# First attention in blocks of 64 queries by 96 keys, two side by side, with the rows of maxima on ScalarE's queue

**Profile.** The page is one execution under the profiler, slowest core; times in us unless marked ns, Lnnn a source line. Parts: engine busy times, 40 slices in busy tenths (PEclk is TensorE's granted clock), DMA queues, the critical chain, the costliest instruction groups (busy, mean ns, idle before and its releaser), DMA issues. The chain is left out here.

```text
span 1057.9 us, 23047 instructions
## 1 busy us (share of the span) xinstructions
PE 889.9 (84%) x9284; PEld 294.0 (28%) x9288; DVE 772.4 (73%) x1003; ACT 659.7 (62%) x1320; POOL 79.1 (7%) x261
## 2 busy tenths in 40 slices
PE   3646666764779999999999999999999999887988
PEld 1324444642211111111111111111111111126457
DVE  5512221774579999999999999999999999206753
ACT  2312222544003888888888888888888888984320
POOL 6111110222000000000000000000000000002000
PEclk9655555886555999999999999999999999998999
DMA  3321100003310000000000000000000000010001
GB/s 100 97 82 50 31 6 5 16 8 97 98 44 1 2 2 1 1 2 1 2 1 1 2 1 2 1 1 2 1 1 2 1 1 1 1 51 2 0 11 30
DMA packets 22954, 20.10 MB, mean 19 GB/s; under 512 B 4340, under 2 KB 22260, under 8 KB 22836
## 3 DMA queue, kind: packets, MB, share of 16 engines
q1 hardware_dynamic: 22848, 18.64, 6.3%
HBM read 4.55 MB, written 1.05 MB: 5 GB/s over the span
## 5 line engine op out<-in xcount | busy, mean ns | idle before, releaser
L1199 DVE TENSOR_REDUCE rawmax<-ps 128x1 f32<-128x1024 f32 x512 | 602.8, 1219 | 43.2 <-PE ps L639 39.0
L957 ACT ACTIVATE QA<-ps 128x512 f32<-128x512 f32 x1024 | 529.0, 624 | 79.6 <-PE ps L660 76.8
L639 PE MATMUL ps<-KA,QA 51*128 51x512 bf16 x1024 | 324.7, 403 | 44.4 <-DMA QA<-big 17.6
L660 PE MATMUL ps<-QA,KA 54*128 54x512 bf16 x1024 | 336.7, 387 | 3.6 <-ACT QA L957 1.5
L671 PE MATMUL ps<-QA,vflat 128*9 128x512 f32 x2048 | 268.5, 596 | 3.4 <-ACT QA L957 1.3
L639 PEld LDWEIGHTS ps<-KA,QA 51*128 51x128 bf16 x1024 | 59.8, 95 | 375.3 <-DVE rawmax L1199 322.0
L660 PEld LDWEIGHTS ps<-QA,KA 54*128 54x128 bf16 x1024 | 73.9, 93 | 106.3 <-ACT QA L957 101.6
L557 PE MATMUL ps<-KA,vflat 32*9 32x64 f32 (+1 forms) x2048 | 40.5, 295 | 25.4 <-issue 19.9
L1100 DVE TENSOR_REDUCE rawmax<-ps 128x16 f32<-128x1024 f32 x16 | 19.6, 1225 | 46.4 <-PE ps L517 44.9
L1414 POOL TENSOR_TENSOR minus_max<-zero,rowmax 128x16 f32<-128x16 f32 x16 | 3.6, 223 | 632.9 <-DVE rowmax L1209 632.9
L671 PEld LDWEIGHTS ps<-QA,vflat 128*9 128x9 f32 x2048 | 30.4, 88 | 65.2 <-issue 50.4
(11 more groups left out here) (151 smaller groups left out, 667.1 us busy)
## 6 DMA issues: line engine op xcount, KB each, us to landing
QA<-big SPq DMA_DIRECT2D x96, 64.0 KB
KA<-big SPq DMA_DIRECT2D x72, 64.0 KB
KA<-big SPq DMA_DIRECT2D x24, 66.0 KB
X<-in_x SPq DMA_DIRECT2D x4, 256.0 KB, 3.8
QA<-mrow SPq DMA_DIRECT2D x64, 3.0 KB
out<-X SPq DMA_DIRECT2D x4, 256.0 KB, 2.3
QA<-mrow SPq DMA_DIRECT2D x32, 6.0 KB
KA<-in_ones SPq DMA_DIRECT2D x4, 97.5 KB
```

The source lines that it names most:

```text
L639: mm = pe.matmul(ps[:, 2 * (k % 2) + i, :], QA1[r0:r0 + ROWS_A, j, q0:q0 + P], KA1[r0:r0 + ROWS_A, j, k0:k0 + CHUNK], start=True, stop=True)
L660: pe.matmul(ps[:, ring_bank(r), :], KA1[r0:r0 + ROWS_B, j, PAD + kt * P:PAD + (kt + 1) * P], QA1[r0:r0 + ROWS_B, j, q0:q0 + CHUNK], start= ...
L957: act.activation(PR1[:, (kt % 4) * HG + hh, :], ps[:, ring_bank(r), :], ACT.Exp, scale=HD ** 0.5)\
L1199: v.tensor_reduce(rawmax[:, u % 2, col:col + 1], ps[:, 2 * (k % 2):2 * (k % 2) + 2, :], AX.XY, ALU.max)\
```

**Old kernel.**

- time, median of 3 runs: 1057.03 us (1056.04 to 1059.55)
- the profiled execution: 1059.65 us, span 1057.9 us
- granted TensorE clock, mean of the span: 0.871
- TensorE matmul busy: 889.9 us (84%), 9284 instructions
- TensorE weight load busy: 294.0 us (28%), 9288 instructions
- VectorE busy: 772.4 us (73%)
- ScalarE busy: 659.7 us (62%)
- GpSimd busy: 79.1 us (7%)

**Reference program.**

```python
# L0_attn_x has the shape (1, 2048, 128); 16 heads of 8; WINDOW = 32
xn = (x - mu) * rsqrt(var + 1e-5) * gamma + beta
q, k, v = split(xn @ w_qkv.T)                      # each (1, 16, 2048, 8)
scores = einsum('bhqd,bhkd->bhqk', q, k) / sqrt(8)
band = abs(idx[:, None] - idx[None, :]) <= WINDOW // 2
scores = where(band, scores, -inf)
attn = softmax(scores, axis=-1)
out = einsum('bhqk,bhkd->bhqd', attn, v)           # back to (1, 2048, 128)
x = x + (residual + out @ w_out.T)                 # residual: the normalised input
# then: gated feed-forward; attention over all 2048 tokens; 16 experts, 4 for each token
```

**Change tried.** Score blocks become 64 by 96, so that a set of 16 heads has two blocks a head instead of four, and it is made in two halves of 8 heads (`e`), each in its own pair of banks for the maxima. The mask is a bfloat16 tile that GpSimd copies from a float32 one. The sums of values come in two blocks of 64 keys. TensorE turns the rows of maxima first in each step, into the free end of bank 6, and the second half of the scores waits for ScalarE's copy of them. The rows go out by ScalarE's own DMA queue, and SyncE's queue keeps only the bulk transfers. VectorE reduces twice a step, ScalarE takes two exponentials a step. The diff, cut:

```diff
-BW, KB = 2 * HALF + 32, P // 32
+BK = 64
+BW = BK + 2 * HALF
...
+        turned_rows = ps[0:48, 6, JH * BW:CHUNK].bitcast(BF16)[:, 0:P]
...
-            weight(maskB[:, :, :], a["maskB"], w2_in)
+            for par in range(2):
+                weight(maskf[BK * par:BK * par + BK, :], a["maskA"][0:BK, 0:BW], mask_in)
...
-            first_parts(0, 0)
-            first_parts(0, 1)
-            first_parts(1, 1)
-            first_max_rows([0])
-            first_parts(1, 0)
-            first_max_rows([1, 2])
-            first_parts(2, 1)
-            first_max_rows([3])
-            first_parts(2, 0)
-            first_max_rows([4, 5])
-            first_parts(3, 1)
-            first_max_rows([6, 7])
-            first_parts(3, 0)
-            first_max_rows(range(8, NT))
+            for c in range(NC):
+                first_parts(c, 1)
+                first_parts(c, 0)
...
             def band_masks(bank):
-                for q in range(KB):
+                for s in range(2):
                     for par in range(2):
                         r0 = 64 * par
-                        pe.matmul(ps[32 * q:32 * q + 32, bank + par, :].rearrange("p (j n) -> p j n", j=HJ),
-                                  maskB[r0:r0 + 64, 0, r0:r0 + 32],
-                                  identb[r0:r0 + 64, r0:r0 + 64].unsqueeze(1).to_broadcast([64, HJ, BW]),
+                        pe.matmul(ps[BK * s:BK * s + BK, bank + par, 0:JH * BW].rearrange("p (j n) -> p j n", j=JH),
+                                  identb[r0:r0 + BK, r0:r0 + BK],
+                                  band_mask[r0:r0 + BK, :].unsqueeze(1).to_broadcast([BK, JH, BW]),
                                   start=True, stop=False, skip_group_check=True)
-            def reach(kb):
-                low = 32 * kb - HALF
+            def reach(m):
+                low = BK * m - HALF
                 return low, max(low, 0), min(low + BW, T)
-            def a_band(i):
-                c = min(i * P + P + HALF - 1, T - 1) // CHUNK
-                pe.wait_ge(k_in[c], 16 * 2 * NPAIR)
-                pe.wait_ge(q_in[i // TPC], 16 * 2 * NPAIR)
+            def a_band(i, e):
+                if e == 0:
+                    c = min(i * P + P + HALF - 1, T - 1) // CHUNK
+                    pe.wait_ge(k_in[c], 16 * 2 * NPAIR)
+                    pe.wait_ge(q_in[i // TPC], 16 * 2 * NPAIR)
                 if i >= 1:
-                    pe.wait_ge(a_read[0], i)
-                band_masks(0)
-                for j in range(HJ):
-                    for q in range(KB):
+                    pe.wait_ge(a_read[0], 2 * i - 1 + e)
+                    if e == 1:
+                        pe.wait_ge(mrow_ready[0], i)
+                bank = 6 * e
+                band_masks(bank)
+                for jj in range(JH):
+                    for s in range(2):
                         for par in range(2):
-                            r0, c0 = 64 * par, i * P + 32 * q
-                            mm = pe.matmul(ps[32 * q:32 * q + 32, par, BW * j:BW * (j + 1)],
-                                           QA0[r0:r0 + ROWS_A, j, c0:c0 + 32], KA0[r0:r0 + ROWS_A, j, c0:c0 + BW],
+                            r0, c0 = 64 * par, i * P + BK * s
+                            mm = pe.matmul(ps[BK * s:BK * s + BK, bank + par, BW * jj:BW * (jj + 1)],
+                                           QA0[r0:r0 + ROWS_A, JH * e + jj, c0:c0 + BK],
+                                           KA0[r0:r0 + ROWS_A, JH * e + jj, c0:c0 + BW],
                                            start=False, stop=True, skip_group_check=True)
                 mm.then_inc(a_made[0], 1)
-            def b_band(i):
-                c = min(i * P + P + HALF - 1, T - 1) // CHUNK
-                pe.wait_ge(q_in[c], 16 * 2 * NPAIR)
-                for t in range(0 if i == 0 else i + 1, min(i + 2, NT)):
-                    pe.wait_ge(band_rows_in[t % 2], 32 * (t // 2 + 1))
-                if i >= 1:
-                    pe.wait_ge(exp_done, i)
+            def b_band(i, e):
+                if e == 0:
+                    c = min(i * P + P + HALF - 1, T - 1) // CHUNK
+                    pe.wait_ge(q_in[c], 16 * 2 * NPAIR)
+                    for t in range(0 if i == 0 else i + 1, min(i + 2, NT)):
+                        pe.wait_ge(band_rows_in[t % 2], 32 * (t // 2 + 1))
+                if i + e >= 1:
+                    pe.wait_ge(exp_done, 2 * i + e)
                 band_masks(2)
-                for j in range(HJ):
-                    for q in range(KB):
-                        low, q0, q1 = reach(KB * i + q)
+                for jj in range(JH):
+                    for s in range(2):
+                        low, q0, q1 = reach(2 * i + s)
                         for par in range(2):
-                            r0, k0 = 64 * par, PAD + i * P + 32 * q
-                            mm = pe.matmul(ps[32 * q:32 * q + 32, 2 + par, BW * j + q0 - low:BW * j + q1 - low],
-                                           KA0[r0:r0 + ROWS_B, j, k0:k0 + 32], QA0[r0:r0 + ROWS_B, j, q0:q1],
+                            r0, k0 = 64 * par, PAD + i * P + BK * s
+                            mm = pe.matmul(ps[BK * s:BK * s + BK, 2 + par, BW * jj + q0 - low:BW * jj + q1 - low],
+                                           KA0[r0:r0 + ROWS_B, JH * e + jj, k0:k0 + BK],
+                                           QA0[r0:r0 + ROWS_B, JH * e + jj, q0:q1],
                                            start=False, stop=True, skip_group_check=True)
                 mm.then_inc(b_made[0], 1)
-            def band_sums(i, later):
-                if later:
-                    pe.wait_ge(pv_done[0], 2 * i + 1)
-                else:
-                    pe.wait_ge(exp_done, i + 1)
-                    if i >= 1:
-                        pe.wait_ge(o_kept[0], i)
+            def band_sums(i):
+                pe.wait_ge(exp_done, 2 * i + 2)
+                if i >= 1:
+                    pe.wait_ge(o_kept[0], i)
                 for g in range(G):
                     for hh in range(HG):
                         h = HG * g + hh
-                        for odd in range(2):
-                            q = 2 * later + odd
-                            low, q0, q1 = reach(KB * i + q)
-                            c0 = g * P + later * BW
-                            mm = pe.matmul(ps[32 * hh:32 * hh + VC, 4 + odd, c0 + q0 - low:c0 + q1 - low],
-                                           V[32 * q:32 * q + 32, i, h, :],
-                                           PR0[32 * q:32 * q + 32, i % 4, h % 2,
-                                               h // 2 * BW + q0 - low:h // 2 * BW + q1 - low],
+                        par, e, jj = h % 2, h // 2 // JH, h // 2 % JH
+                        for s in range(2):
+                            low, q0, q1 = reach(2 * i + s)
+                            mm = pe.matmul(ps[32 * hh:32 * hh + VC, 4 + s, g * BW + q0 - low:g * BW + q1 - low],
+                                           V[BK * s:BK * s + BK, i, h, :],
+                                           PR0[BK * s:BK * s + BK, i % 4, e, par, jj * BW + q0 - low:jj * BW + q1 - low],
                                            start=True, stop=True, skip_group_check=True)
                 mm.then_inc(pv_done[0], 1)
             def turn_band(i):
                 pe.wait_ge(mparts_ready[0], i + 1)
-                if i >= 2:
-                    pe.wait_ge(mrow_ready[0], i - 1)
-                pe.transpose(ps[:, 6 + i % 2, :].bitcast(BF16)[0:48, 0:P], mparts[:, 0:48],
-                             identb[:, :]).then_inc(mt_made[0], 1)
+                pe.transpose(turned_rows, mparts[:, 0:48], identb[:, :]).then_inc(mt_made[0], 1)
             for i in range(NT + BAND_SUM_LAG):
-                if i < NT:
-                    a_band(i)
-                if i >= BAND_SUM_LAG:
-                    band_sums(i - BAND_SUM_LAG, 0)
                 if 0 <= i - ROWS_LAG < NT:
                     turn_band(i - ROWS_LAG)
+                if i < NT:
+                    a_band(i, 0)
+                    a_band(i, 1)
+                if 0 <= i - BAND_LAG < NT:
+                    b_band(i - BAND_LAG, 0)
                 if i >= BAND_SUM_LAG:
-                    band_sums(i - BAND_SUM_LAG, 1)
+                    band_sums(i - BAND_SUM_LAG)
                 if 0 <= i - BAND_LAG < NT:
-                    b_band(i - BAND_LAG)
+                    b_band(i - BAND_LAG, 1)
...
-                act.activation(mrow0[:, i % 2, :], ps[:, 6 + i % 2, :].bitcast(BF16)[0:48, 0:P], ACT.Copy)\
-                   .then_inc(mrow_ready[0], 1)
+                act.activation(mrow0[:, i % 2, :], turned_rows, ACT.Copy).then_inc(mrow_ready[0], 1)
+                act.wait_ge(mrow_ready[0], i + 1)
+                for par in range(2):
+                    act.dma_start(QA0[64 * par + ROW_MAX:64 * par + ROW_MAX + 3, :, i * P:(i + 1) * P],
```

(88 more changed lines are left out.)

**Predicted.** The prediction took TensorE's instruction rate to bound the first attention. 16 score steps saving 2.7 us each (43 us, less some early), three draining steps about 2 each and most of an 8.2 us wait made 45 us: 1012 us, 80% range 995 to 1033.

**Effect.** New time over old: 0.9528, so faster.

The changed kernel takes 1008.35 us (median of 4 runs, 1004.52 to 1009.42) beside 1057.42 us for the kernel before: 0.9528 of it, 95% interval 0.9498 to 0.9558, or 49 us less. The profiled execution has a span of 1007.6 us.

What follows compares the result with a forecast made beforehand.

Steps and rivals of the forecast that it cites:

- a limit on the rate of instructions: First attention, TensorE: about 31 ns for each matmul with its weight load; 145 matmuls a step would take 4.5 us.
- the likeliest case: First attention after the change: 5.5 us a step in place of 8.2, and a time of 1012 us.
- the other reading: First attention, TensorE: a 1.6 us stall with every 254 instructions; 6.5 us a step, about 1030 us; no separate chance given.
- streams of 4.1: First attention, TensorE: the longer products, fewer of them side by side, were estimated at 4.1 us at the low clock.
- The loop through ScalarE: First attention: scores, sums, copies, exponential and row copy with hand-overs, about 5.4 us; 5.5 us a step was taken.
- three draining ones: Draining steps of the first attention: three of them save about 2 us each.
- an early wait of 8.2 us: First attention: one wait for rows of maxima behind the bulk transfers, 8.2 us, which should mostly go.
- the fear: First attention: rows sharing transfer engines with bulk cost 8.2 us in each of ten steps, about 1096 us; slower 0.04.

**Why the prediction was right.**

**What bounded the kernel: right, and the main cause.** The prediction read TensorE's pauses in the first attention as a limit on the rate of instructions, about 31 ns for a matmul with its weight load, and not as arithmetic. The runs show it, and this is the main cause of the gain. The time fell from 1057.42 to 1008.35 us when a step of 128 tokens went from 273 matmuls to 145. With everything else of the change kept and the products only cut in halves, so that a step has 273 again, the kernel took 1060.62 us, 1.0006 of the kernel before (0.9988 to 1.0023). With 209 a step it took 1028.36 us. Over ten steps in the middle of the stage:

| kernel | matmuls a step | at 31 ns, us | measured step, us |
|---|---|---|---|
| changed | 145 | 4.5 | 4.8 |
| changed, scores split | 209 | 6.5 | 6.4 |
| changed, all split | 273 | 8.5 | 8.4 |
| before | 273 | 8.5 | 8.0 |

The matmul and its weight load are counted together; no run separates them. The rival was that the new order (the transposition first in each step), the halves and the queues made the difference. With the old number of instructions they make none on balance: they keep 3.7 us in the first five steps and lose 5.1 us in the rest. In the changed kernel itself the number of instructions isn't the only limit left: in the ten middle steps TensorE stood 3.8 us with "issue" and 7.7 us for ScalarE and GpSimd.

**That a limit on rate is no fixed stall: right in the likeliest case.** The prediction had priced the other reading, 1.6 us for every 254 instructions whatever runs between, at 6.5 us a step and 1030 us. (It doesn't say how 6.5 comes about: 145 matmuls would bring 1.8 us of stall, which gives 5.9 us on top of its streams of 4.1 and 7.3 on top of its loop of 5.5.) In the changed kernel the pauses come at the same 126 or 127 matmuls, or at two and four times that number, but between 105 and 114 us they are only 0.15 to 0.49 us long, where TensorE had worked longer or waited for other engines meanwhile. So the supply goes on while TensorE works or waits, and only what is short at the end of a block is seen as a pause.

**The loop through ScalarE: too long.** The prediction took 5.5 us a step, because it summed a loop of scores, sums, copies, exponential and row copy to 5.4 us. The ten middle steps took 4.8 us on average, and one without a pause for instructions 4.1 us. The terms that were mis-sized: the sums of values took 0.96 us in place of 1.3, a score half with its masks about 0.5 in place of 0.7, two copies 0.65 from the first start to the last end (103.37 to 104.02) in place of 0.9. The first two were priced at the low clock, which these steps didn't have: the granted clock was 0.50 before and 0.83 on average from 74 to 114 us after. Over the three steps from 100.98 to 114.42 us a step is 4.48 us, which is the 145 x 31 ns = 4.5 us that the prediction had given for instructions alone. Its estimate of 4.1 us for the streams at the low clock was too small: a step that ran almost wholly at that clock took 4.8 us with TensorE busy nearly throughout.

**The sum: right by two errors of opposite sign.** It forecast 1012 us from 2.7 us saved in each of 16 steps, less something at the start, and 2 us in each of three draining ones: 43 and 6 us, with most of an early wait of 8.2 us on top, and it took 45 us without working out what comes off. The first five steps saved 1.6 us each (30.0 to 22.2 us in all), the next ten 3.2 each (80.1 to 48.0), the drain 8.8 us. The steps that were to be cut "less" were cut much less: the first three even grew by 4.8 us in all, since TensorE turns the maxima first and waits for GpSimd's split of them (2.8 to 3.1 us at 47.68, 52.19 and 56.70), while the two after them lost 12.6 us, with the wait of 8.2 us for rows gone. The others were cut more than forecast. That the total came within 4 us of the forecast is luck in so far as these errors cancel. All 48.7 us passed to the end one for one, as forecast.

**The rows of maxima on ScalarE's queue: the fear didn't come true.** The strongest way to a slower kernel was that they would wait behind bulk transfers on the shared engines. They didn't hold the kernel up: in the changed kernel's first attention none of TensorE's waits names the transfer of these rows. With the rows put back on SyncE's queue the changed kernel took 1021.89 us, 0.9638 of the kernel before where the changed kernel has 0.9528, so the queue is worth about 1.1%, 12 us. The same move alone in the kernel before was worth 0.5%, 1052.92 us (0.9922 to 0.9973). It may be worth more beside short steps, since these sooner need the next chunk of operands, which in the shared queue waits for rows of maxima not yet made; the two intervals lie close together, and no run isolates this reason.

The Trainium skill's "Trainium Kernel Development and Optimization", section "Key Constraints", says that queues of several engines run on the same 16 DMA engines and that issuing from several only saves the sequencer's issue time. Here it did more: taking the rows out of SyncE's fixed order was worth about 12 us (0.9528 of the kernel before in place of 0.9638).

**What to carry to other kernels.**

Where TensorE runs hundreds of small matmuls, count them between two pauses: pauses at equal counts, in the middle of a run of like products, are a limit on instructions, and then fewer and longer products pay, here even though the score blocks compute half again as many elements (two of 64 by 96 a head in place of four of 32 by 64). Test it by cutting products in halves: if the time grows with the count at the same columns, and the pauses keep their spacing, the count is the price. And keep transfers that wait for a result out of a queue that also has to fetch what the next results need.

**What the runs showed of the hardware.**

TensorE's pauses go by blocks of instructions. Between two neighbouring pauses lay 126 or 127 matmuls with their weight loads, some 254 instructions, before the change, after it, and with half or all of its products split, and a block took 3.6 to 4.7 us. The instruction queue moved 73 packets before, 65 with the scores split and 57 after: 16 fewer for 4092 fewer matmuls and weight loads, 256 each. That a pause is the wait for the next block is read from these equal counts; the trace names only "issue". The Trainium skill's "Runtime: NRT & Kernel Launch", section "Instruction fetch mechanics", says that instructions are refilled in blocks of 256; the trace agrees, with 256 a packet. It also says that the cost of crossing a block is mostly hidden; here it wasn't, with pauses of about 1.6 us in the middle of the first attention before the change, and 39.5 us of them there in all. What bounds the refill itself, and why a block takes longer in one place than in another, stays open.

The spacing doesn't follow TensorE's clock: with the scores split, blocks of 127 matmuls took 3.67 and 4.00 us at a granted clock of 1.00 (2.4 GHz), and with all products split 3.93 us at 0.50 (1.2 GHz).

I hadn't expected the granted clock to rise in the first attention. It was 0.50 from 74 to 155 us before, with TensorE pausing about every 4 us; after, it was 0.50 from 86 to 95 us and 1.00 from 96 to 105 us, after TensorE had worked from 90.3 us on with hardly a pause. With the products split back to 273 a step it was 0.50 to 0.51 there again. But with the scores alone split it was 1.00 from 97.5 to 105.2 us across pauses of 0.8 and 1.9 us, so short pauses alone don't account for it. The higher clock shortens the streams by a third (64 sum products: 1.49 us at the low clock, 0.96 at the high one). It can't be the main cause of the gain: the changed kernel's step that ran almost wholly at 0.50 took 4.8 us, no more than the average of the ten middle steps, where the kernel before needed 8.0 at the same clock.
